# Expert layers on tiles of 128 rows instead of 256, with weights loaded once per expert

### What does this kernel compute?

```python
probs = softmax(mla_out @ router_w + router_b)
topw, topi = top_k(probs, 2)
topw = topw / (topw.sum(-1, keepdims=True) + 1e-08)
combine = sum(one_hot(topi, E) * topw[..., None], axis=-2)
h1 = einsum('bsd,edf->ebsf', mla_out, w1) + b1[:, None, None, :]   # w1: 8 x 512 x 1024
h1 = gelu(h1, approximate=False)
h2 = einsum('ebsf,efd->ebsd', h1, w2) + b2[:, None, None, :]       # w2: 8 x 1024 x 512
moe_out = einsum('bse,ebsd->bsd', combine, h2)
return hs + 0.3 * moe_out
```

### What does the change do?

- A tile has 128 rows; 32 tiles take the place of 20. In both layers the rows (or hidden values) are now stationary and 512 weight columns move; the hidden values are therefore transposed on TensorE (8 transposes a tile) before the second layer. The bias of the first layer is now added by VectorE ahead of the Gelu.
- A tile's weights are 16 units of 128x512, handled as 8 pieces of two units. Pieces 3 and 7 (4 units) aren't split: they go as plain float32 through one matmul for each unit. The other 12 units take three float32r matmuls each.
- The raw weights lie in a ring with room for two experts and are loaded once per expert; the first two experts are loaded at the start of the attention stage. SyncE issues a later load when the plan's counts say that the expert two places earlier has been used, without following each tile. The biases have rings and loads of their own; the first layer's bias no longer goes through a transposed copy in HBM.
- ScalarE issues the loads of the rows, three tiles ahead. The weighting of the output moves from VectorE to GpSimd.
- The first layer of tile t+1 is placed around the transposes and ahead of the second layer of tile t. The loop is unrolled.

The diff, cut to its core:

```diff
-TR = 256
-TW = TR // P
+TR = P
 NT = (TOP * B * S + E * (TR - 1)) // TR
 NTE = -(-B * S // TR)
-W1_ORDER = (*range(0, FC, 2), *range(1, FC, 2))
+HALF = FF // 2
+UNITS = 2 * KC + FC
+PIECES = UNITS // 2
+WHOLE = (3, 7)
+XS = 4
+ITEMS = 6
...
-CLEARS = 12
+CLEARS = 14
...
+def raw_units(k):
+    first = 4 * (k % 2) + k // 2 if k < KC else 2 * k
+    return first, first + (3 if k < KC else 2), 2 if k < KC else 1
...
+                def load_raw(e, part):
+                    if part == 0:
+                        sp.dma_start(raw[:, e % 2, 0:2 * KC, :].rearrange("p (c h) n -> p c (h n)", c=KC),
+                                     w1[e].rearrange("(c p) n -> p c n", p=P)).then_inc(raw_loaded[0], 16)
+                    else:
+                        sp.dma_start(raw[:, e % 2, 2 * KC:UNITS, :], w2[e].rearrange("(f p) n -> p f n", p=P))                             .then_inc(raw_loaded[1], 16)
...
+                def reload_raw(e, part):
+                    lows, uses = (expert_value(1 + 2 * part + i, e - 2, PIECES * (NT + 2)) for i in range(2))
+                    sp.wait_ge(raw_loaded[part], e * 16)
+                    sp.wait_ge(low_done, lows)
+                    sp.wait_ge(used, uses)
+                    load_raw(e, part)
...
+                def reload_b1(e):
+                    tiles = expert_value(0, e - 2, NT)
+                    sp.wait_ge(b1_loaded, e * 16)
+                    sp.wait_ge(biased, 2 * tiles)
+                    load_b1(e)
...
+                for e in range(2):
+                    for part in range(2):
+                        load_raw(e, part)
+                sp.dma_start(out.rearrange("b s d -> s b d"), x_all[:, :, :]).then_inc(base_stored, 16)
+                sp.wait_ge(base_stored, 16)
+                for e in range(2):
+                    load_b1(e)
+                    load_b2(e)
...
+                reload_raw(2, 0)
+                reload_b1(2)
+                for e in range(2, E):
+                    if e + 1 < E:
+                        reload_raw(e + 1, 0)
+                        reload_b1(e + 1)
+                    reload_raw(e, 1)
+                    reload_b2(e)
+                sp.wait_ge(added, NT * 16)
...
-                    if t + w > 0:
-                        pool.wait_ge(added[1 - w], (t + w) * 16)
-                    pool.indirect_dma_start(out.rearrange("b s d -> (b s) d"), bass.IndirectOffsetOnAxis(ap=row_i[t % 2][:, w, :], axis=0),
-                                            y_t[w][:, :], None, bounds_check=B * S - 1, oob_is_err=False,
-                                            compute_op=ALU.add).then_inc(added[w], 16)
+                pool.wait_ge(items_loaded[t % ITEMS], (t // ITEMS + 1) * 16)
+                pool.wait_ge(y_sb, t + 1)
+                pool.tensor_scalar(y_t[t % 2][:, :], y_t[t % 2][:, :], item_t[t % ITEMS][:, 0:1], None, ALU.mult)                     .then_inc(y_weighted, 1)
+                pool.wait_ge(row_ready, t + 1)
+                pool.wait_ge(y_weighted, t + 1)
+                if t > 0:
+                    pool.wait_ge(added, t * 16)
+                pool.indirect_dma_start(out.rearrange("b s d -> (b s) d"),
+                                        bass.IndirectOffsetOnAxis(ap=row_i[t % 2][:, :], axis=0), y_t[t % 2][:, :], None,
+                                        bounds_check=B * S - 1, oob_is_err=False, compute_op=ALU.add).then_inc(added, 16)
         @block.scalar
...
+            def split_high(t, k, slot):
+                if t > 0:
+                    act.wait_ge(used, USED_NTH[t - 1, k])
+                act.activation(part_of(w1h, w2h, k), raw_of(slot, k), ACT.Copy).then_inc(high_done, 1)
+            def load_rows(t):
+                row = tile_value(act, 0, t, 0, E * LIST - TR)
+                if t >= XS:
+                    act.wait_ge(xT_ps, t - XS + 1)
+                act.dma_start(xs[t % XS][:, :], lists[bass.ds(row, TR), :]).then_inc(xs_loaded[t % XS], 16)
+                if t >= ITEMS:
+                    act.wait_ge(y_weighted, t - ITEMS + 1)
+                act.dma_start(item_t[t % ITEMS][:, :], items[bass.ds(row, TR), :]).then_inc(items_loaded[t % ITEMS], 16)
...
+            def high_hidden(t, h):
+                act.wait_ge(hT_ps, 2 * t + h + 1)
+                if t > 0:
+                    act.wait_ge(used, USED_NTH[t - 1, PIECES - 1])
+                n = 4 - 2 * h
+                act.activation(h1Th[:, 4 * h:4 * h + n, :], bank[2 + h][:, 0:n * P].rearrange("p (f n) -> p f n", f=n),
+                               ACT.Copy).then_inc(h1Th_done, 1)
...
+            def whole_hidden(t):
+                act.activation(h1Tw[:, :, :], bank[3][:, 2 * P:4 * P].rearrange("p (f n) -> p f n", f=2), ACT.Copy)                     .then_inc(h1Tw_done, 1)
...
+            for t in range(3):
+                load_rows(t)
+            for k in (4, 5, 6):
+                split_high(0, k, 0)
+            high_rows(0)
+            whole_rows(0)
+            need = need_of(act, 1)
+            split_high(1, 0, slot_of(need))
+            gelu(0, 0)
+            high_rows(1)
+            whole_rows(1)
+            split_high(1, 1, slot_of(need))
+            gelu(0, 1)
+            split_high(1, 2, slot_of(need))
+            for t in range(NT):
+                if t > 0:
+                    split_high(t, 6, slot_of(before_need))
+                if t + 3 < NT:
+                    load_rows(t + 3)
+                for h in range(2):
+                    high_hidden(t, h)
+                whole_hidden(t)
+                if t + 2 < NT:
+                    high_rows(t + 2)
+                    whole_rows(t + 2)
+                    following = need_of(act, t + 2)
+                if t + 1 < NT:
+                    gelu(t + 1, 0)
+                if t + 2 < NT:
+                    act.wait_ge(raw_loaded[0], following)
+                    split_high(t + 2, 0, slot_of(following))
+                    split_high(t + 2, 1, slot_of(following))
+                if t + 1 < NT:
+                    gelu(t + 1, 1)
+                if t + 2 < NT:
+                    split_high(t + 2, 2, slot_of(following))
+                if t + 1 < NT:
+                    act.wait_ge(raw_loaded[1], need)
+                    split_high(t + 1, 4, slot_of(need))
+                    split_high(t + 1, 5, slot_of(need))
+                before_need, need = need, following
...
+            def piece_ready(t, k):
+                if k not in WHOLE:
+                    pe.wait_ge(high_done, HIGH_NTH[t, k])
+                    pe.wait_ge(low_done, LOW_NTH[t, k])
+            def raw_unit(slot, u):
+                return raw[:, bass.ds(slot, 1), u, :].rearrange("p o n -> p (o n)")
+            def hidden(t, h, slot):
+                if h == 0:
+                    pe.wait_ge(xTh_done, t + 1)
+                    pe.wait_ge(xTl_done, t + 1)
+                if t > 0:
+                    pe.wait_ge(biased, 2 * t - 1 + h)
+                for c in range(KC):
+                    if c % 2 == 0:
+                        piece_ready(t, 2 * h + c // 2)
+                    if 2 * h + c // 2 in WHOLE:
+                        if c == 2:
+                            pe.wait_ge(xTw_done, t + 1)
+                        m = nc.tensor.matmul(bank[h][:, :], xTw[t % 2][:, c - 2, :], raw_unit(slot, 2 * c + h),
+                                             start=False, stop=(c == KC - 1))
+                        continue
+                    wh, wl = (w[:, c, h * HALF:(h + 1) * HALF] for w in (w1h, w1l))
+                    nc.tensor.matmul(bank[h][:, :], xTl[t % 2][:, c, :], wh, start=(c == 0), stop=False)
+                    nc.tensor.matmul(bank[h][:, :], xTh[t % 2][:, c, :], wl, start=False, stop=False)
+                    m = nc.tensor.matmul(bank[h][:, :], xTh[t % 2][:, c, :], wh, start=False, stop=(c == KC - 1))
+                    if c % 2 == 1:
+                        m.then_inc(used, 1)
+                if h == 1:
+                    m.then_inc(used, 1)
+            def hidden_transposes(t):
+                for h in range(2):
+                    pe.wait_ge(gelu_done, 2 * t + h + 1)
+                    if t > 0:
+                        pe.wait_ge(h1Tl_done, 2 * t - 1 + h)
+                        pe.wait_ge(h1Tw_done, t)
+                    for f in range(4):
+                        m = nc.tensor.transpose(bank[2 + h][:, f * P:(f + 1) * P],
+                                                h1[t % 2][:, (4 * h + f) * P:(4 * h + f + 1) * P], ident[:, :])
+                    m.then_inc(hT_ps, 1)
+            def result(t, slot):
+                if t >= 2:
+                    pe.wait_ge(y_sb, t - 1)
+                for f in range(FC):
+                    if f % 4 == 0:
+                        pe.wait_ge(h1Th_done, 2 * t + f // 4 + 1)
+                        pe.wait_ge(h1Tl_done, 2 * t + f // 4 + 1)
+                    if f % 2 == 0:
+                        piece_ready(t, KC + f // 2)
```

(243 more changed lines are left out.)

183 lines of the change are left out of this document (50 added, 133 removed).

### What does the profiler show before the change?

How to read it: one execution, slowest core, us unless ns; L and a number is a source line. 1 busy time by engine, 2 the same in 40 slices (tenths; PEclk the granted TensorE clock), 3 DMA queues, 4 the chain that set the end, 5 groups by cost and what they waited for, 6 DMA issues and landing times.

```text
span 1191.8 us, 21195 instructions
## 1 busy us (share of the span) xinstructions
PE 1096.9 (92%) x6788; PEld 901.8 (76%) x6788; DVE 852.4 (72%) x1986; ACT 580.6 (49%) x1292; POOL 267.7 (22%) x222
## 2 busy tenths in 40 slices
PE   3999999968999989999999929999999999999997
PEld 3666666646666668877788718998999999899986
DVE  3765555538999966666676538888888888878874
ACT  1344444345666624444443415565556466555642
POOL 1033000015666611222222220111111111121111
PEclk9999999998999999999999959999999999999999
DMA  7344332349990000100112347657867785877660
GB/s 198 112 131 139 106 99 99 122 84 342 381 372 10 0 13 15 29 23 19 28 28 65 102 150 265 216 189 254 252 209 238 232 263 176 261 237 233 212 214 1
DMA packets 123840, 182.32 MB, mean 153 GB/s; under 512 B 36904, under 2 KB 38156, under 8 KB 123800
## 3 DMA queue, kind: packets, MB, share of 16 engines
q1 hardware_dynamic: 112894, 165.73, 41.2%
q0 software_dynamic: 10496, 15.27, 6.5%
q10 hardware_dynamic: 410, 0.82, 0.2%
HBM read 133.74 MB, written 51.95 MB: 156 GB/s over the span
## 4 chain that ended last, share of the span: by engine, by line
PE 68%; DVE 12%; ACT 6%; DMA 5%; issue 5%; SPq 2%; POOL 1%; DVEq 1%; ACTq 0%; POOLq 0%
PE bank L1018 7%; PE bank L1211 7%; PE bank L1213 6%; PE bank L1212 6%; PE bank L1227 6%; PE bank L1229 6%; PE bank L1228 6%; DMA ctx<-in_ctx_dram 5%; PE bank L1103 4%; DVE Wel L1415 3%; PE bank L1177 3%; PE bank L1071 2%; PE bank L1080 2%; ACT att L850 2%; PE bank L1119 2%
## 5 line engine op out<-in xcount | busy, mean ns | idle before, releaser
L1211 PE MATMUL bank<-mTh,w1l 128*128 128x256 f32 x640 | 181.9, 284 | 4.7 <-DVE w1l L1614 4.7
L1213 PE MATMUL bank<-mTh,w1h 128*128 128x256 f32 x640 | 181.8, 284 | 0.0
L1212 PE MATMUL bank<-mTl,w1h 128*128 128x256 f32 x640 | 181.8, 284 | 0.0
L722 POOL DMA_INDIRECT out_dram<-y_t,row_i x40 | 70.5, 1763 | 415.6 <-DVE y_t L1638 336.8
L920 ACT ACTIVATE w2h<-raw 128x512 fp32r<-128x512 f32 x160 | 99.6, 623 | 110.1 <-PE bank L1229 108.3
L695 POOL TENSOR_TENSOR We<-We,W_hc 128x512 f32<-128x512 f32 x64 | 100.1, 1595 | 211.8 <-ACT We L810 211.8
L1211 PEld LDWEIGHTS bank<-mTh,w1l 128*128 128x128 f32 x640 | 123.5, 193 | 5.8 <-issue 5.1
L1227 PE MATMUL bank<-w2h,h1l 128*128 128x512 f32 x320 | 126.4, 395 | 0.0
L1229 PE MATMUL bank<-w2h,h1h 128*128 128x512 f32 x320 | 124.8, 390 | 0.0
L1228 PE MATMUL bank<-w2l,h1h 128*128 128x512 f32 x320 | 124.6, 390 | 0.0
L1212 PEld LDWEIGHTS bank<-mTl,w1h 128*128 128x128 f32 x640 | 123.5, 193 | 0.7
(11 more groups left out here) (206 smaller groups left out, 2377.3 us busy)
## 6 DMA issues: line engine op xcount, KB each, us to landing
raw<-in_L_ffn_w_dram SPq DMA_DIRECT2D x40, 1024.0 KB, 7.1
raw<-in_L_ffn_w_dram SPq DMA_DIRECT2D x20, 2048.0 KB, 9.3
lists<-zeros SPq DMA_DIRECT2D x12, 2560.0 KB, 21.1
ctx<-in_ctx_dram SPq DMA_DIRECT2D x16, 768.0 KB
xs<-lists SPq DMA_DIRECT2D x20, 512.0 KB, 8.3
ctx<-in_ctx_dram SPq DMA_DIRECT2D x16, 512.0 KB
b_t<-in_L_ffn_b_dram SPq DMA_DIRECT2D x20, 256.0 KB, 5.8
out_dram<-x_all SPq DMA_DIRECT2D x1, 3200.0 KB
```

What stands on the lines that cost most here:

```text
L1211: nc.tensor.matmul(bank[f % 2][:, 0:TR], wl, mTh[p][:, c, :], start=(c == 0), stop=False)
L1212: nc.tensor.matmul(bank[f % 2][:, 0:TR], wh, mTl[p][:, c, :], start=False, stop=False)
L1213: m = nc.tensor.matmul(bank[f % 2][:, 0:TR], wh, mTh[p][:, c, :], start=False, stop=(c == KC - 1))
```

### How fast was the old version?

| | |
|---|---|
| median of 3 runs | 1198.41 us (1194.61 to 1200.72) |
| profiled execution, its time | 1193.44 us |
| its span | 1191.8 us |
| PE (TensorE matmul) busy | 1096.9 us, 92% |
| DVE (VectorE) busy | 852.4 us, 72% |
| ACT (ScalarE) busy | 580.6 us, 49% |
| POOL (GpSimd) busy | 267.7 us, 22% |
| DMA traffic | 182.32 MB, mean 153 GB/s |

### What happened to the run time?

The kernel now needs 2.6% less time.

The changed kernel takes 1165.55 us (median of 4 runs, 1162.81 to 1168.53) against 1197.49 us for the kernel before (now the median of 4 runs; 1198.41 us was the median of the first 3). The ratio is 0.974 (0.972 to 0.977): 32 us less. The forecast was 1173 us, within 1150 to 1198 us.

The account below looks back on a forecast made before the run. TensorE was taken to bound the expert loop. Its 42 us saving, less 10 us for waits, 4 us for filling and 3 us for plan and weighting, left 25 us less: 1173 us, range 1150 to 1198 us.

Parts of the forecast that it names:

- The sum: Whole kernel: 42 us off the expert loop, less 17 us for waits, filling, plan and weighting, nets 25 us less.
- The terms of TensorE: Expert loop: matmuls and transposes sum to 8.3 + 3.7 + 1.3 = 13.3 us a tile, 425 us for 32 tiles.
- Loading fewer weights takes nothing off the path: Expert loop: loading a third of the weight bytes saves no time, since TensorE never waits for them there.
- VectorE close behind, 12.3 us a tile: Expert loop: VectorE's work makes 11.3 us a tile, about 12.3 with gaps between some 14 instructions, close behind TensorE.
- 10 us for engines that wait on each other: Expert loop: VectorE and ScalarE work in program order with waits on each other, adding 0.3 us a tile, 10 us in all.
- Start, filling and end, 7 us: Around the loop: filling the pipeline 4 us, longer plan and GpSimd weighting about 3 us; the start hardly shortens.
- The other side, GpSimd's weighting slowing VectorE to 15 us a tile: Expert loop: VectorE slowed or waiting for ScalarE, loop 480 us, kernel about 1220 us; chance of slower 0.12.

### Why was the prediction right, and where it was wrong?

**Main cause.** The kernel got 32 us faster because 32 tiles of 128 rows are 4,096 rows and 20 tiles of 256 are 5,120: the fixed number of tiles must cover every list padded to whole tiles, and smaller tiles pad less. With the old loop cut to 16 tiles (4,096 rows; the last four tiles left out) the kernel took 1106.07 us, 91 us under its 1197.5 us and 59 us under the changed kernel. Per row the new loop is the dearer one: 13.09 us for 128 rows, 26.2 us for 256, against 23.35 us. At full pace that is 32 x 13.09 = 418.9 us against 467.2 us. What makes it dearer can be estimated from the traces: transposing the hidden values, which the old loop didn't need, is 0.87 us of TensorE a tile, and the four unsplit units add 4 x (0.86 - 0.69) = 0.7 us.

**The sum.** The forecast was 42 us off the loop, less 10 us for waits, 4 us for filling and 3 us for the plan and the weighting: 25 us. Measured in the profiles, the four are 48.3, 10.4, 8.2 and 0.3 us, which leaves 29 us; the medians differ by 32 us. So the total fell near the forecast because a faster tile and a shorter start made up for the longer filling.

**The terms of TensorE.** The forecast said 13.3 us a tile: 36 float32r matmuls at 0.23 us, four plain float32 ones at 3.66 us together, and 12 transposes. 13.09 us were measured. This was right in its sum, but one row was misread. The 3.66 us for the attention's output projection were taken as four plain float32 matmuls. The kernel has two there, which the trace counts as four instructions, and they ran at a lower clock. The granted clock was 0.57 over the 20 us around them, and 0.50 (the lower level, 1.2 GHz) over their own 3.7 us:

```profile
680.00:700.00 20.00, 10.26 (x52) 6.91 (x51) 10.43 (x63) 2.87 (x6) 8.48 (x10) 0.57 0.18 49
```

At 657.80 us in the kernel before, with the granted clock at 1.00, two such matmuls took 1.80 us. Twice as long for half as many gave the right term by luck. In the changed kernel's timeline two plain matmuls (again four instructions) begin at 1142.36 us and the next instruction 1.72 us later:

```profile
1142.36 1.88 PE L1364 MATMUL bank<-raw,h1Tw 128*128 x4
...
1144.08 1.04 PE L1348 MATMUL bank<-ident,h 128*128 128x128 f32 x8
```

So a plain float32 matmul of 512 columns costs 0.86 us and the three float32r matmuls that it replaces 3 x 0.23 = 0.69 us. The Trainium skill, FP8 and Floating Point Precision, section TensorE Precision Notes, counts four passes through the array for true float32; the trace's 0.86 / 0.23 = 3.7 agrees roughly.

**Loading fewer weights takes nothing off the path.** Right. The forecast put the new loads at a third of the old bytes, but 8 experts instead of 20 tiles is 40%; that didn't matter. With three quarters of the weight bytes taken from 19 of the old kernel's 20 tiles the ratio was 0.9988 (0.9974 to 1.0001).

**VectorE close behind, 12.3 us a tile.** Wrong in size. It was busy 87.0 of 108 us in an undisturbed stretch, 10.5 us a tile (ScalarE, forecast at about 10 us, was busy 71.6 of them, 8.7 us a tile). The step that failed was to add gaps between instructions to their durations, which gave 11.3 and then 12.3 us. Three pieces of 1.22 us are one stretch of 3.49 us, not 3.66 us plus gaps: consecutive instructions overlap.

```profile
843.44 3.49 DVE L1769 TENSOR_TENSOR w1l<-raw,w1h 128x1024 fp32r<-128x1024 f32 x3
```

With all 16 units split VectorE was busy without a break and a tile took 12.73 us; that kernel took 1161.14 us. So the four unsplit units cost 0.36 us a tile at full pace instead of saving time; what they buy is slack. At the start and at changes of experts the intervals exceed the undisturbed pace by 17.3 us with all units split and by 10.4 us with four unsplit, in one profile each.

**10 us for engines that wait on each other.** The size was right and the reason wrong. Undisturbed tiles ran at 13.09 us with no such loss. Instead 10.4 us went at changes of experts, 2.2 us of it in the first three tiles. In SyncE's list the second-layer weights of an expert stand behind the first-layer weights of the next, which must wait for a slot. So two 2 MB loads went out together, at 836 and 838 us, and ScalarE waited 8.17 us for the second. With the second-layer loads of the later experts moved ahead the kernel took 1160.17 us, beside 1166.23 us for the changed kernel, and no tile near 852 or 985 us took more than 13.2 us. With the loads in plain order of experts all the way, the second tile was stalled by 7.8 us and the kernel took 1164.35 us.

**Start, filling and end, 7 us.** The forecast had 4 us for filling and 3 us for the plan and the weighting. Filling and draining took more: 437.5 - 418.9 - 10.4 = 8.2 us. The hand-over from the last routing matmul to the first expert matmul, which was to grow by the longer plan, fell from 22.6 us (694.38 to 716.97) to 19.4 us (698.91 to 718.32). The weights were there already, and the rows' load took 2.7 us from issue to landing, not 6.3. The plan did grow, by about 1.5 us. The end from the last matmul grew from 7.6 to 11.1 us: 1.4 us of this lie ahead of the issue of the last output DMA, with the weighting now on GpSimd, and 2.1 us behind it, for which no cause is shown. In one profile each the part ahead of the experts was 4.5 us longer after the change. That is no effect of it that can be shown: the same code ended routing at 694.35 us in another execution and at 701.25 us in a third one with other loads later on. The four parts (ahead of the experts, hand-over, loop, end) give the difference of the spans: +4.5 - 3.2 - 29.7 + 3.5 = -24.9 us.

**The other side, GpSimd's weighting slowing VectorE to 15 us a tile.** It went the other way. GpSimd took 3.44 us for the weighting where VectorE was splitting weights and 1.56 us where VectorE had nothing to do (849.65 us), while VectorE's pieces kept their 1.22 us. GpSimd has 7 us of idle time ahead of each weighting, so only the last tile's 1.56 us, against 0.49 us on VectorE before, are on the path. The Trainium skill, SBUF — State Buffer, section SBUF: two separate sides, says that a VectorE operation with two inputs in SBUF and a GpSimd operation that reads SBUF exclude each other for a whole instruction; the trace agrees in part. GpSimd starts 0.26 us behind two splits at 1014.63 us and takes 1.88 us longer than alone, while VectorE loses nothing. That is more than the 0.96 us that were left of the first split. It suggests that GpSimd gave way to the second split as well, but durations on GpSimd are rough, and no run tests it:

```profile
1014.63 2.35 DVE L1769 TENSOR_TENSOR w2l<-raw,w2h 128x1024 fp32r<-128x1024 f32 x2
1014.89 3.44 POOL L775 TENSOR_SCALAR y_t<-y_t,item_t 128x512 f32<-128x512 f32 x1 [8.70 <-DVE y_t L1801]
```

### What carries over to other kernels?

Where a fixed number of tiles has to cover lists of unknown lengths, count rows worked through before anything else: here a loop that is 12% dearer per row still won, since it works through 20% fewer rows. Before a duration becomes a price, look at how many instructions the program has there and at the granted clock of that stretch. Take the pace of an engine from start to start, not from durations plus gaps. In a ring filled by one in-order queue, a load that must wait for a slot holds back the loads behind it whose slots are free, so order the list by when slots come free, which depends on how many tiles each expert gets.

### What did the runs show of the hardware?

- A plain float32 matmul shows as two instructions in the trace, and costs 0.86 us with 512 columns at a granted clock of 1.00 (1.72 us for two) and 1.83 us at 0.50 (3.66 us for two).
- VectorE's and GpSimd's operations on SBUF collided at GpSimd's cost alone: 3.44 us against 1.56 us for the same 128x512 weighting, while VectorE's splits stayed at 1.22 us.
- Consecutive VectorE instructions without a wait between them start about 0.08 us before the one ahead has ended (three of 1.22 us in 3.49 us).
- 127 GB/s less DMA traffic into SBUF changed the busy times of TensorE, VectorE and ScalarE by less than 1% in the old loop (TensorE 464.95 against 467.00 us, VectorE 379.82 against 378.22 us, ScalarE 263.50 against 261.41 us).
